# Routing and dispatch of the first mixture moved into the first cross-attention, and the time-shift's blend moved to TensorE

**Trace summary.** How to read it: one execution, slowest core, us unless ns; L and a number is a source line. 1 busy time by engine, 2 the same in 40 slices (tenths; PEclk the granted TensorE clock), 3 DMA queues, 4 the chain that set the end, 5 groups by cost and what they waited for, 6 DMA issues and landing times. The chain is left out here.

```text
span 983.4 us, 20432 instructions
## 1 busy us (share of the span) xinstructions
PE 780.2 (79%) x6873; PEld 503.3 (51%) x6873; DVE 617.1 (63%) x1871; ACT 386.9 (39%) x998; POOL 360.4 (37%) x521
## 2 busy tenths in 40 slices
PE   2799999976978999798821993776789999889990
PEld 1466666664545555455511662444435555547870
DVE  3788888755535656259940675888836566475564
ACT  1344444430534555522200332333358777403440
POOL 4000001103434655305774452233334446562551
PEclk9999999986979999999955996778869999989995
DMA  5970000001455011301001795521011111123437
GB/s 180 435 317 2 2 1 0 1 2 51 153 201 191 24 34 41 113 1 41 10 4 29 226 276 195 182 87 59 1 33 35 41 33 59 51 81 116 149 124 256
DMA packets 69696, 94.32 MB, mean 96 GB/s; under 512 B 10391, under 2 KB 60721, under 8 KB 68448
## 3 DMA queue, kind: packets, MB, share of 16 engines
q1 hardware_dynamic: 61584, 82.10, 24.9%
q0 software_dynamic: 8016, 11.00, 3.3%
HBM read 50.04 MB, written 52.77 MB: 105 GB/s over the span
## 5 line engine op out<-in xcount | busy, mean ns | idle before, releaser
L871 ACT ACTIVATE c_e<-bank 128x512 f32<-128x512 f32 x256 | 132.1, 603 | 94.4 <-PE bank L818 76.8
L480 POOL TENSOR_TENSOR rstd<-moments,minus_half 128x1 f32<-128x1 f32 x80 | 49.8, 623 | 233.7 <-DVE moments L474 233.7
L917 DVE TENSOR_REDUCE c_max<-bank 128x2 f32<-128x512 f32 x128 | 83.1, 683 | 74.6 <-PE bank L793 74.6
L1446 POOL DMA_INDIRECT xp_dram<-both,m_slot x64 | 62.7, 979 | 53.0 <-issue 52.7
L767 PE MATMUL bank<-c_e,c_vT 128*32 128x256 f32 x1024 | 69.4, 389 | 3.6 <-DVE c_att L905 3.4
L767 PE MATMUL bank<-c_e,const 128*32 128x256 f32 x1024 | 67.5, 380 | 0.0
L793 PE MATMUL bank<-c_k,c_qm 32*128 32x256 f32 x512 | 46.8, 456 | 13.4 <-issue 10.2
L2107 POOL DMA_INDIRECT back_dram<-c_e,t_to x39 | 37.9, 972 | 39.6 <-DVE t_to L2061 28.9
L818 PE MATMUL bank<-c_q,c_k 32*128 32x256 f32 x512 | 48.9, 415 | 4.0 <-DVE c_max L917 4.0
L767 PEld LDWEIGHTS bank<-c_e,c_vT 128*32 128x32 f32 x1024 | 27.5, 110 | 40.7 <-issue 30.0
L905 DVE TENSOR_TENSOR c_att<-bank,c_inv 128x256 f32<-128x256 f32 x32 | 13.5, 422 | 52.4 <-ACT c_inv L882 52.4
(11 more groups left out here) (285 smaller groups left out, 1907.7 us busy)
## 6 DMA issues: line engine op xcount, KB each, us to landing
xp_dram<-c_e SPq DMA_DIRECT2D x8, 2048.0 KB, 21.9
both<-back_dram SPq DMA_DIRECT2D x24, 512.0 KB, 4.1
back_dram<-both SPq DMA_DIRECT2D x16, 512.0 KB, 4.6
wgu<-in_W_gu SPq DMA_DIRECT2D x32, 256.0 KB, 3.7
d_x<-xp_dram SPq DMA_DIRECT2D x39, 128.5 KB
c_ctx<-in_context SPq DMA_DIRECT2D x32, 128.0 KB, 2.3
c_vT_in<-in_contextT SPq DMA_DIRECT2D x32, 128.0 KB, 2.2
wdn<-in_W_down SPq DMA_DIRECT2D x32, 128.0 KB, 4.1
```

The lines of the kernel that those rows point to most:

```text
L480: nc.gpsimd.tensor_tensor(rstd[:, bass.ds(b, 1)], moments[:, b, 1:2], minus_half[:, 0:1], ALU.pow).then_inc(ready or rstd_ready, 1)
L871: nc.scalar.activation(c_e[:, b % 2, par, j, :], bank[:, banks[j], :], ACT.Exp, scale=scale).then_inc(cross["e_ready"], 1)
L917: nc.vector.tensor_reduce(c_max[:, t % 2, par, :, at:at + 1], bank[:, ring0(t, 8 * par + j), :].rearrange("p (a m) -> p a m", a=2), AX.X, ...
L1446: pool.indirect_dma_start(out=xp_dram, out_offset=bass.IndirectOffsetOnAxis(ap=m_slot[:, b, k:k + 1], axis=0), in_=rows[:, b, :], in_offse ...
```

**Starting point.**

| what | value |
|---|---|
| time, median of 3 runs (lowest to highest) | 990.21 us (988.7 to 999.12) |
| the profiled execution | 985.24 us, span 983.4 us |
| busy over the span: TensorE, VectorE, ScalarE, GpSimd | 79%, 63%, 39%, 37% |
| TensorE, 350 to 375 us (cross-attention) | busy 24.32 of 25 us, granted clock 1.00 |
| TensorE, 428 to 490 us (shared expert and router) | busy 55.41 of 62 us, granted clock 1.00 |
| TensorE, 490 to 534 us | busy 6.40 of 44 us, granted clock 0.54 |
| TensorE's wait for the first dispatched rows, before 534 us | 33.9 us |
| TensorE, 630 to 735 us (mostly the time shift) | busy 78.45 of 105 us, granted clock 0.77 |
| VectorE, the same stretch | busy 80.78 us |
| shared expert: gate and up (64 matmul passes), down (64) | 32.0 us, 18.7 us |

**Reference program.**

```python
x = x + attn0(layernorm(x))
x = x + xattn0(layernorm(x), ctx, ctx)          # 8 heads; rows and columns exchanged
h = layernorm(x)                                # first mixture: 32 experts, 4 of them a row, room for 80 rows each
scores = sigmoid(h @ router_w.T); sc = scores + e_bias
groups = top_k(sc in 8 groups: sum of the best two, 3)
idx = top_k(sc, masked to the groups chosen, 4); w = 2.5 * scores[idx] / sum(scores[idx])
slot = idx * 80 + (rank of the row among the rows of that expert)    # rank >= 80 is dropped
Xp = h[slots]; Y = (silu(Xp @ W_gate) * (Xp @ W_up)) @ W_down
x = x + scatter_add(Y * w) + (silu(h @ shared_gate.T) * (h @ shared_up.T)) @ shared_down.T
h = layernorm(x)                                # second layer
g = sigmoid(gate)
s = (roll(h, -64, rows) @ W_shift.T) * g + h * (1 - g)
k, v = layernorm_affine(s) @ W_key.T, ... @ W_value.T
x = x + scan(exp(-u * sigmoid(k)) * v, decay) @ W_output.T
x = x + xattn1(layernorm(x), ctx, ctx)
x = x + mixture1(layernorm(x))
```

**Modification.** The router, the ranks and the dispatch of the first mixture run inside the cross-attention's loops, with its stage lengthened by seven steps, in which the shared expert runs four batches at a time: it keeps its hidden values transposed, so their transposes go away. The ring of score banks has six banks, and bank 3 serves the transposed maxima, the transposes of rows, the logits and the ranks. The normalized rows are made by GpSimd, and the sigmoid of the scores of the first twelve batches is made from an exponential and VectorE's reciprocal. In the time shift TensorE adds the blend's second term by matmuls with a diagonal matrix, statistics and normalization read PSUM, and GpSimd adds the gathered rows in pairs.

```diff
-        RING0 = (4, 5, 6, 7, 1, 2, 3)
+        RING0 = (4, 5, 6, 7, 1, 2)
...
+        r_pair = [sb(f"r_pair{i}", [128, RG, GROUPS, 2]) for i in range(2)]
+        m_ranks = bank[:, 3, D + EX0:D + EX0 + RG * EX0].rearrange("p (b e) -> p b e", e=EX0)
+        m_sig0 = c_e[:, 0].rearrange("p a b c -> p (a b c)")[:, 0:1024].rearrange("p (a c) -> p a c", a=2)
+        m_hid0 = c_e[:, 0].rearrange("p a b c -> p (a b c)")[:, 1024:3072].rearrange("p (g a c) -> p g a c", g=2, a=2)
+        HIDDEN0 = ({NB + 4: 0, NB + 5: 2, NB + 6: 3, NB + 7: 4, NB + 8: 5, NB + 9: 6}, {NB + 4: 1})
...
-        f_part = sb("f_part", [128, 2, D])
-        f_xs = h_all[:, 14:16, :]
+        f_hT = h_all[:, 12:15, :].rearrange("p b c -> p (b c)").rearrange("p (a t c) -> p a t c", a=2, t=KT)
+        f_keep = sb("f_keep", [128, KT, 128])
...
             def maxima(t):
                 pe.wait_ge(S["max_ready"], HX * t + HX)
+                await_count(pe, S["mx_ready"], t)
+                await_count(pe, m_s_ready, t - 5)
                 for par in range(2):
                     for mh in range(2):
                         mm = nc.tensor.transpose(
-                            bank[:, ring0(t, 16), par * D + mh * 128:par * D + mh * 128 + 128],
+                            bank[:, 3, par * D + mh * 128:par * D + mh * 128 + 128],
                             c_max[:, t % 2, par, mh, :], ident)
                 mm.then_inc(S["mT_in_psum"], 1)
 
@@ -837,30 +837,43 @@
             pe.wait_ge(a_v_ready, NB)
             pe.wait_ge(a_oT_ready, NB)
             pe.wait_ge(pad_ready, 3)
-            for t in range(NB + 3):
+            for t in range(NB + 10):
                 if t < NB:
                     scores(t, 0)
+                if ranked_at(t):
+                    rank_rows0(pe, t, (t - RG - 9) // RG)
                 if 2 <= t < NB + 2:
                     scores_T(t, 0)
-                if t >= 3:
+                if 3 <= t < NB + 3:
                     pe.wait_ge(S["vT_ready"], 2 * (t - 2))
                     pe.wait_ge(S["e_ready"], HX * (t - 3) + 4)
                     if t == 3:
                         pe.wait_ge(x_ready, done)
                     await_count(pe, S["att_ready"], t - 3)
                     weigh(pe, t - 3, 0, 0, 0)
+                if 6 <= t < NB + 6:
+                    turn_rows0(pe, t, t - 6)
                 if t < NB:
                     scores(t, 1)
-                if t >= 3:
+                if 3 <= t < NB + 3:
                     weigh(pe, t - 3, 0, 1, 0)
+                if t == NB + 3:
+                    gate_up0(pe, 0)
+                if 6 <= t < NB + 6:
+                    route_logits0(pe, t - 6)
                 if 2 <= t < NB + 2:
                     scores_T(t, 1)
-                if t >= 3:
+                if 3 <= t < NB + 3:
                     pe.wait_ge(S["e_ready"], HX * (t - 3) + 8)
                     weigh(pe, t - 3, 1, 0, 0)
                     weigh(pe, t - 3, 1, 1, 0).then_inc(S["pv_done"], 1)
                 if t < NB:
                     maxima(t)
+                if t in (NB + 5, NB + 7, NB + 9):
+                    down0(pe, (t - NB - 5) // 2, done + NB)
+                if NB + 3 <= t < NB + 10:
+                    gate_up0(pe, t - NB - 2)
+            down0(pe, 3, done + NB)
...
+                    exps(act, t - 2, t - 2, [ring0(t, 4 + j) for j in range(4)], 0, DX ** -0.5)
+                if t == NB + 3:
+                    nc.scalar.preload_act_table(ACT.Sigmoid)
+                    first_of_last(act)
+                if 6 <= t < NB + 6:
+                    keep_hT0(act, t - 6)
+                if t in (NB + 3, NB + 4):
+                    sigmoid0(act, t - NB - 3)
+                if 6 <= t < NB + 6:
+                    keep_scores(act, t - 6)
+                if t >= NB + 5:
+                    sigmoid0(act, t - NB - 3)
+                if 2 <= t < NB + 2:
+                    exps(act, t - 2, t - 2, [ring0(t, 12 + j) for j in range(4)], 1, DX ** -0.5)
+            sigmoid0(act, 7)
...
+                    route0_at(dve, t, par)
+                    if t in HIDDEN0[par]:
+                        hidden0(dve, HIDDEN0[par][t])
+                if t in (NB + 6, NB + 8):
+                    add0(dve, t - NB - 6)
+                    add0(dve, t - NB - 5)
+            hidden0(dve, 7)
+            for q in range(4, 8):
+                add0(dve, q)
...
                     pool_rstd(pool, t - 5, rdone + NB)
+                    scaled_row(pool, t - 5, rdone + NB)
+                if RG + 10 <= t < RG + 10 + RG + 1:
+                    send_slots(pool, t - RG - 10)
...
+            for b in range(RG + 1, NB):
+                send_slots(pool, b)
+        def scaled_row(pool, b, done):
+            pool.wait_ge(rstd_ready, done + b + 1)
+            nc.gpsimd.tensor_scalar(rows[:, b, 0:D], x_sb[:, b, :], moments[:, b, 0:1], rstd[:, b:b + 1],
+                                    ALU.subtract, ALU.mult).then_inc(m_h_ready, 1)
...
+        def turn_rows0(pe, t, r):
+            pe.wait_ge(m_h_ready, r + 1)
+            pe.wait_ge(cross["mx_ready"], min(t, NB))
+            await_count(pe, m_s_ready, r)
+            await_count(pe, r_taken, (t - RG - 5) // RG)
+            for i in range(KT):
+                mm = nc.tensor.transpose(bank[:, 3, i * T:(i + 1) * T], rows[:, r, i * 128:(i + 1) * 128], ident)
+            mm.then_inc(m_hT_in_psum, 1)
+        def route_logits0(pe, r):
+            if r == 0:
+                pe.wait_ge(m_w_loaded, 16 * 4)
+            pe.wait_ge(m_hT_ready, r + 1)
+            for i in range(KT):
+                mm = nc.tensor.matmul(bank[:, 3, D:D + EX0], l_hT[:, i, r, :], m_wr[:, i, :],
+                                      start=(i == 0), stop=(i == KT - 1))
+            mm.then_inc(m_logit_in_psum, 1)
+        def ranked_at(t):
+            return t >= RG + 9 and t % RG == 1 and t <= NB + 9
+        def rank_rows0(pe, t, g):
+            pe.wait_ge(m_hot_ready, g + 1)
+            pe.wait_ge(cross["mx_ready"], min(t, NB))
+            pe.wait_ge(m_s_ready, min(t - 6, NB))
+            nc.tensor.matmul(m_ranks, table("before"), r_chosen[:, :, :], start=True, stop=False)
+            for b in range(RG - 1):
+                nc.tensor.matmul(m_ranks[:, b + 1:RG, :], ones,
+                                 r_chosen[:, b:b + 1, :].to_broadcast([128, RG - 1 - b, EX0]),
+                                 start=False, stop=False)
+            nc.tensor.matmul(m_ranks, ones, r_seen[:, :].unsqueeze(1).to_broadcast([128, RG, EX0]),
+                             start=False, stop=True).then_inc(m_rank_in_psum, 1)
...
+        def gate_up0(pe, i):
+            g, c = i // 2, i % 2
+            pe.wait_ge(m_hT_ready, RG * g + RG)
+            await_count(pe, m_hid_ready, i - 1)
+            for up in range(2):
+                for k in range(KT):
+                    mm = nc.tensor.matmul(bank[:, 4 + 2 * c + up, :],
+                                          m_wgu[:, k, up * SH0 + c * 128:up * SH0 + c * 128 + 128],
+                                          l_hT[:, k, RG * g:RG * g + RG, :], start=(k == 0), stop=(k == KT - 1))
+            mm.then_inc(m_gu_in_psum, 1)
...
+        def down0(pe, g, done):
+            pe.wait_ge(m_hid_ready, 2 * g + 2)
+            for q in range(2 * g, 2 * g + 2):
+                await_count(pe, x_ready, done + 2 * (q - 1))
+                for i in range(2):
+                    b = 2 * (q % 2) + i
+                    for c in range(2):
+                        mm = nc.tensor.matmul(bank[:, 1 + q % 2, i * D:i * D + D], m_hid0[:, g % 2, c, b * T:b * T + T],
+                                              m_wdn[:, c, :], start=(c == 0), stop=(c == 1))
+                mm.then_inc(m_out_in_psum, 1)
+        def keep_hT0(act, r):
+            act.wait_ge(m_hT_in_psum, r + 1)
+            nc.scalar.copy(l_hT[:, :, r, :], bank[:, 3, 0:D].rearrange("p (t c) -> p t c", t=KT)
+                           ).then_inc(m_hT_ready, 1)
...
+        def exp_scores(g):
+            return g < NB // RG - 1
+        def keep_scores(act, r):
+            g = r // RG
+            act.wait_ge(m_logit_in_psum, r + 1)
+            await_count(act, m_hot_ready, g - 1)
+            kept, logit = r_score[:, g % 2, r % RG, :], bank[:, 3, D:D + EX0]
+            if exp_scores(g):
+                nc.scalar.activation(kept, logit, ACT.Exp, scale=-1.0).then_inc(m_s_ready, 1)
+            elif r % RG == 0:
+                nc.scalar.copy(kept, logit).then_inc(m_s_ready, 1)
+            else:
+                nc.scalar.activation(kept, logit, ACT.Sigmoid).then_inc(m_s_ready, 1)
...
+        def hidden0(dve, i):
+            count = dve_chain
+            g, c = i // 2, i % 2
+            dve.wait_ge(m_sig_ready, i + 1)
+            await_count(dve, m_out_in_psum, 2 * (g - 1))
+            count.did(nc.vector.tensor_tensor(m_sig0[:, c, :], bank[:, 4 + 2 * c, :], m_sig0[:, c, :], ALU.mult))
+            count.sync(dve)
```

(186 more changed lines are left out.)

175 lines of the change are left out of this document (43 added, 132 removed).

**Forecast.** GpSimd's scatter was taken to hold the kernel around the first mixture, VectorE the time shift. 990 less 24 us (experts' earlier start) and 14 us (time shift) gave 952 us, range 928 to 976 us.

**After the run.** Run time went down by 3.5%.

| | before | after |
|---|---|---|
| time, median of 4 runs each (lowest to highest) | 990.77 us (988.7 to 999.12) | 957.57 us (954.95 to 959.54) |
| ratio after to before, 95% interval | | 0.9648 (0.9588 to 0.9708) |
| the profiled execution, span | 985.24, 983.4 us | 956.86, 955.0 us |
| last attention product of the first cross-attention | 413.5 us | 438.4 us |
| first rows of the experts copied (ScalarE) | 536.7 us | 512.7 us |

The changed kernel is 33 us faster by the medians. The profiled execution of before was quicker than any of its timed runs, so the two spans stand only 28.4 us apart. Read down the table: the first cross-attention ends 24.9 us later, the experts start 24.0 us earlier all the same, the time shift ends 34.3 us earlier, and 4.2 us of that are gone by the end of the second cross-attention.

What follows compares the result with a forecast made beforehand.

Steps and rivals of the forecast that it cites:

- The experts' start: First mixture: experts start near 510 instead of 534 us, 24 us gained.
- the forecast's chain of the last slots and 20 us of sends: Behind the first cross-attention: last slots some 48 us later, four batches of scatter 20.5 us, landing 2 us.
- The cross-attention's growth: First cross-attention: 27 us longer in all, the last weighing at 439 instead of 412 us.
- TensorE's added transposes and logits: Routed cross-attention steps: each batch adds about 1.1 us on TensorE.
- every rank step: First cross-attention: every fourth step adds 2.3 us of ranks on TensorE.
- The way to slower: Cross-attention: routing on VectorE delays maxima, ten steps grow 8 us each, time near 1005 us; chance of slower 0.06.
- The time shift: Time-shift stage: VectorE loses four operations of 0.42 us, TensorE gets four matmul passes a step; 14 us gained.
- the 0.9 us a step: Time-shift stage: net gain counted for each of 16 steps, 14 us in all.
- the chain through GpSimd's power: Time-shift stage: expected to stay, within the count of 0.9 us gained a step.

Runs made afterwards that it cites:

- the three variants of the changed kernel: The changed kernel with all sends behind the cross-attention (ratio 0.9751), with the time shift of before (0.9675), or with pair adds behind the power (0.9521).

**Why the prediction was right, and where its terms were off.**

The main cause of the gain is the scatter's early start. Before, GpSimd's 64 indirect DMAs, 1.28 us each, ran from 450 to 531 us and the experts waited for the last of them; after the change they start at 398 us. With the change in place but no send inside the cross-attention, the experts started 17 us later (529.7 instead of 512.7 us in the traces), and the kernel's time was 0.9751 of that before instead of 0.9648. The rest of what the experts gained (7 of 24 us as the traces stand, 9.7 of 26.2 counted from the end of the first self-attention) comes from first slots that are ready when GpSimd's loop of the cross-attention ends, so that even without early sends the scatter began 7 us earlier than before. The new time-shift stage adds 10 us. The shared expert done four batches at a time didn't hold TensorE at the experts' start: its last products began at 499 us, and the first dispatched rows were copied at 512.7.

**The experts' start: right, 24 us forecast, 24.0 measured.** The forecast put the last weighing near 439 us, the last slots 48 us behind it and four batches of scatter behind those. The last attention product came at 438.4, the last slots at 487.1, the last send at 507.2 us. That the two figures agree to a tenth is luck, since the trace before had started 2.2 us quicker; from a common point the gain is 26.2 us. Behind the cross-attention two limits stand close together. One is the forecast's chain of the last slots and 20 us of sends. The other, which the forecast doesn't name, is GpSimd's own pace: 44 sends were left at 447 us, 56 us of work, and it waited only 5.6 us for slots among them. Earlier slots alone would have brought the experts forward by no more than that.

**The cross-attention's growth: the sum about right, its parts not.** 27 us were forecast, and its last product came 24.9 us later, 2.2 us of which the trace already had at the end of the first self-attention. Behind the first copy of the maxima it grew by 21.6 us. The forecast took a step as 8.75 us, from counting weighing matmuls in a stretch that reached into the faster last steps; read from one operation a step it is 9.63 us. It gave TensorE's added transposes and logits 1.1 us a step and every rank step 2.3 us, which makes some 17 us over its ten routed steps; the rest of the 27 had no row behind it, and the shorter ring no price of its own. Measured, the kernel before with only the ring cut to six banks has steps longer by 1.28 us, 9.8 us over the stage; the routing adds another 0.4 us to an ordinary step, although TensorE's transposes and logits take 1.07 us there (0.44 and 0.63), and the step with the first group's ranks took no more than its neighbours (11.5 us, from one copy of the maxima at 377.90 us to the next at 389.37). So the sum came near by luck. TensorE's busy share was the misleading number: 53.3 of 55 us with seven banks and 53.0 of 55 us with six, although the step is 13% longer. Part of that busy time is slack that added work fills. What the change would gain with seven banks was not run.

**The way to slower was real, but small.** Routing on the in-order VectorE does delay the maxima where it begins a group of four batches. The timeline of the changed kernel there:

```profile
394.20 1.15 PE L793 MATMUL bank<-c_k,c_qm 32*128 32x256 f32 x16
394.49 0.29 DVE L1409 TENSOR_TENSOR r_sc<-r_own,m_bias 128x128 f32<-128x128 f32 x1
...
396.56 0.19 DVE L1418 TENSOR_TENSOR r_g<-r_g 128x32 f32<-128x32 f32 x1
396.79 0.69 DVE L943 TENSOR_REDUCE c_max<-bank 128x2 f32<-128x512 f32 x1
...
398.46 0.72 PEld L816 LDWEIGHTS bank<-c_q,c_k 32*128 32x128 f32 x10 [0.63 <-DVE c_max L943]
```

The scores were made from 394.2 us, their first maximum waits until 396.8 us behind the routing, and TensorE's next scores wait for the bank that it frees. The two steps with scores in which a group begins took 12.7 and 14.3 us instead of 11.3 to 11.5; in the three variants of the changed kernel both took 12.7. The price of that way is 2.6 to 4.3 us, where some 50 were feared.

**The time shift: the mechanism right, the size too big.** 0.9 us a step, 14 us, were forecast; the steps came 5.27 us apart instead of 5.94, which is 10 us. VectorE did lose four operations of 0.42 us, 1.68 us a step. But it waits 0.75 us instead of 0.44 for GpSimd's power, which the pair adds now precede, an operation that meets those adds takes 0.53 instead of 0.16 us, and the normalization from PSUM 0.53 instead of 0.41. These give back 0.8 us. Another 0.24 us a step comes back because consecutive operations of VectorE overlap a little in the traces: durations and waits of a middle step add up to 0.75 us more than the step before, and to 0.51 us more after. An operation that goes takes its overlap with it, so it saves less than its 0.42 us. Together this accounts for the middle steps, which shrank from 6.39 to 5.76 us. So the forecast's step that was mis-sized is the 0.9 us a step: it expected the chain through GpSimd's power to stay as it was, and the pair adds lengthened it. With the power put ahead of the pair adds the steps came 4.94 us apart, 1.0 us less than before, and the kernel's time was 0.9521 of that before.

**Behind that** nothing was forecast. In the traced execution the way into the second cross-attention took 36.0 us instead of 31.8, with TensorE's granted clock at its lower level (1.2 GHz) for longer. The kernel before with six score banks, which has the old time shift, showed 35.6 us there, and two kernels with the new one 31.9 and 32.3, so the new stage alone doesn't explain it. Of the 34.3 us that the changed kernel was ahead at the end of the time shift, these 4.2 us and another 1.7 behind the second cross-attention are gone at the end of its span. What makes a trace take the shorter or the longer way stays open.

**What to carry to other kernels.**

Find the serial resource behind a wait and ask when it can start: here one GpSimd queue had 82 us of sends, and the gain came from starting them under another stage, even though that stage grew by more than 20 us. Price a shortened ring of buffers by itself: the bank taken from it cost 1.28 us a step, the work that it was taken for 0.4 us in an ordinary one, and a TensorE that looks 97% busy foretold neither. When work moves from a full engine to another, see where it lands in that engine's order: two adds put ahead of a power that VectorE waits for gave back about half of what they saved (0.5 of 0.84 us in a middle step).

**What the runs showed of the hardware.**

VectorE and GpSimd held each other up in SBUF. VectorE's sum of two 128x2 tiles, 0.16 us alone, began 0.22 us into GpSimd's two adds of 1.40 us in all and took 0.53 us, until about the end of the first of them; with the adds moved, it took 0.16 us again and VectorE's 128x256 normalization beside them took 0.80 us instead of 0.41. It went the other way too: in the changed kernel's cross-attention a 128x256 sum of GpSimd, 0.73 us as a rule, took 1.18 us where it began (417.00 us) under a VectorE operation on two SBUF tiles that ran from 416.44 to 417.60 us. The Trainium skill, page SBUF — State Buffer, section "SBUF: two separate sides", says that the two engines share a pair of ports as "an exclusive lock, not a bandwidth split", for VectorE operations with two SBUF inputs or in a two-port mode. The trace agrees: the 128x2 sum, which has two SBUF inputs and moves almost nothing, was held as long as the first add had left to run (to 642.0 us, if the two adds are taken as equally long; the sum ended at 642.05).

GpSimd's indirect DMA of 128 rows has nearly the same pace in all kernels here, 0.97 us and 0.30 us until the next, also inside the cross-attention, where only the first one of a batch took 1.1 to 1.25 us. GpSimd's normalization of a batch took 1.22 us, where VectorE had taken 0.40 us for it.
